# v's products at the first two pairs of the next batch, y's turning and the projections a pair later, output's products at two pairs

## The chip, the core and the metric

The kernel runs on one core of a Trainium2 chip. The metric is the device time of one execution in microseconds. The core's engines each run their own instruction list and meet through semaphores: TensorE (PE, matrix products and transposes into PSUM), VectorE (DVE), ScalarE (ACT), GpSimd (POOL), and SyncE (SP), which issues most of the transfers.

## What is computed

Two layers follow each other on x of shape (8, 256, 512). The change touches the first two blocks of the first layer: a self-attention with 16 heads of 32, and a cross-attention to a context of the same shape. After them come an MLP and a second layer, which stay as they are.

```
ln_out = layernorm(hidden_states, ln1_s, ln1_b)
qkv = ln_out @ w_qkv + b_qkv
q, k, v = jnp.split(qkv, 3, axis=-1)
ctx = merge_heads(attention(split_heads(q), split_heads(k), split_heads(v), ltor_mask))
attn_out = ctx @ w_ao + b_ao
x = hidden_states + attn_out
ln_out = layernorm(x, ln2_s, ln2_b)
q = ln_out @ w_q + b_q
kv = encoder_states @ w_kv + b_kv
k, v = jnp.split(kv, 2, axis=-1)
ctx = merge_heads(attention(split_heads(q), split_heads(k), split_heads(v), cross_mask))
cross_out = ctx @ w_co + b_co
x = x + cross_out
```

with scores = (q k / sqrt(32)) * mask - 10000 * (1 - mask), a softmax over the keys, and the values weighed by it.

## The kernel before

Sixteen batches g = 0 to 15 run through one pipeline: 0 to 7 are the self-attention, 8 to 15 the cross-attention. A batch is cut into eight pairs of heads, u = 0 to 7, and each engine has a function `step` that goes through the pairs and does at each what is written for that number. So the order on an engine is written by hand, and every engine waits at the head of its own list. Each product in full precision is made of three, from a rounded part (`_hi`) and a rest (`_lo`): a projection of the input needs it rounded (GpSimd) and split (VectorE) first.

At pair u of batch g the engines do this, work of batch g + 1 and g - 1 being mixed in:

- TensorE: `scores` of pair u (into one PSUM buffer, so they wait until VectorE has read those of pair u - 1), `turn_probs` of pair u - 2, at some pairs `weigh_v` (it turns the reciprocals of the sums and weighs the values). `turn_x` of g + 1 stands at pair 1, `turn_c` at 2, the four chunks of q and k (`project_qk`, each two tiles of 12 products) at 3, 4, 6 and 7 (`QK_SLOTS`), `project_o` of g - 1 (24 products) at 5, and `project_v` of g + 1 (24 products) behind pair 7.
- VectorE: `mask_scores` of pair u (one product, four sums with maximum), then `bias_v_rows` at 0, `recips` and `scale_cx`, `split_y` at 2, `split_c` at 3, `split_cx` at 4, `split_qk` behind each chunk, `add_res` and `norm_stats` at 5, `normalise` at 6.
- ScalarE: `copy_probs` of pair u - 2, `exps` of pair u, `copy_recip`, `scale_y` at 1, `copy_c` at 2, `round_qk` behind each chunk.
- GpSimd: `round_y`, `round_c`, `round_cx`, `make_rstd`, `bias_res`, in that order once per batch, and the loads of the second block's weights and bias rows between batches 6 and 8.
- SyncE: for each batch the input, then `stack` half 0 (24 small transfers that lay q and k out for the scores, once chunk 1 is split), the store of the batch before, `load_res`, `stack` half 1. Scores 0 to 3 need half 0, scores 4 to 7 half 1.

The projections, the turned x and output all pass through the same two PSUM banks, `ps_p`; a user waits until the one before has been read, as with `qk_lo_made`, `v_made` or `x_made`.

## Time and profile before

| | us |
|---|---|
| median of three runs | 1853.71 (1851.29 to 1854.82) |
| the profiled execution | 1850.48 |
| its span | 1848.6 |
| PE busy in the span | 1614.0 (87%) |
| DVE busy | 1174.4 (64%) |
| ACT busy | 968.4 (52%) |
| POOL busy | 323.6 (18%) |

The first 820 us or so are the two attentions. Shares over the whole span say little about them, since the MLP behind them keeps TensorE full and the others nearly idle; a stretch from the first scores of a batch to those of the next is the unit to read.

### The profile page before, as it was taken

To read this page: it belongs to the slowest core of one execution; us is meant where nothing else is said; L and a number is where in the kernel's file an instruction comes from. 1 tells how busy PE (TensorE), PEld (TensorE's weight loads), DVE (VectorE), ACT (ScalarE), POOL (GpSimd) and SP (SyncE) were. 2 spreads that over 40 slices of the span, in tenths; PEclk is the share of its full clock that TensorE was granted. 3 is DMA by queue.
4 is the path that set the end of the run, shared out by engine and by line. 5 is a ranking of instruction groups with operands and counts; after the bars stand their busy time and mean duration, and the time that the engine had idled before them with its cause. 6 is when DMAs were issued, how large, how long until landed. Compare 5 with 4: busy or idle time off the path is not lost. (4 is left out here: it accounts for less than half of the span.)

```text
span 1848.6 us, 32773 instructions
## 1 busy us (share of the span) xinstructions
PE 1614.0 (87%) x11072; PEld 1111.4 (60%) x11072; DVE 1174.4 (64%) x2301; ACT 968.4 (52%) x2062; POOL 323.6 (18%) x337
## 2 busy tenths in 40 slices
PE   5889989978888898777999999957999899989993
PEld 4777777766777777657888888842333333323320
DVE  5777777787888888664222222327677778768752
ACT  3666666665766666662111111103566666666674
POOL 4011111111111111122222211210102212212212
PEclk9999999989999999978999999977999999999996
DMA  6344444454544444522010112162465546546511
GB/s 208 68 98 104 102 99 102 115 149 115 140 117 116 120 119 108 159 104 85 35 35 35 34 34 66 58 154 71 113 169 141 138 135 161 131 131 168 118 57 59
DMA packets 139696, 197.29 MB, mean 107 GB/s; under 512 B 20432, under 2 KB 72280, under 8 KB 139576
## 3 DMA queue, kind: packets, MB, share of 16 engines
q1 hardware_dynamic: 134136, 180.79, 37.7%
q0 software_dynamic: 3104, 10.49, 1.9%
q10 hardware_dynamic: 2336, 4.46, 0.7%
q8 instruction: 70, 1.15, 0.3%
q14 instruction: 50, 0.41, 0.1%
HBM read 93.75 MB, written 42.73 MB: 74 GB/s over the span
## 5 line engine op out<-in xcount | busy, mean ns | idle before, releaser
L2168 DVE TENSOR_REDUCE style_mx<-style_ps_a 128x2 f32<-128x1024 f32 x256 | 308.9, 1222 | 56.8 <-PE style_ps_a L2397 54.7
L2010 ACT ACTIVATE style_probs<-style_ps_s 128x1024 f32<-128x1024 f32 x256 | 261.7, 1022 | 138.8 <-PE style_ps_s L2421 123.3
L455 ACT ACTIVATE attn_sc<-attn_sc,attn_neg_max 128x256 f32<-128x256 f32 x512 | 254.3, 501 | 98.0 <-DVE attn_neg_max L613 97.0
L613 DVE CUSTOM_DVE_ANT_0 attn_sc<-attn_sc,attn_mask_add 128x256 f32<-128x256 f32 x512 | 222.7, 490 | 18.4 <-DVE attn_sc L602 0.2
L1180 DVE TENSOR_TENSOR mlp_g_lo<-mlp_g,mlp_g_hi 128x512 fp32r<-128x512 f32 x64 | 51.8, 809 | 274.5 <-POOL mlp_g_hi L1068 274.5
L1129 ACT ACTIVATE mlp_g<-mlp_ps_h,mlp_b_col 128x256 f32<-128x256 f32 x128 | 53.8, 472 | 299.6 <-PE mlp_ps_h L1246 299.6
L465 ACT ACTIVATE attn_probs_t<-attn_ps_t 128x1024 f32<-128x1024 f32 x128 | 130.9, 1022 | 134.5 <-PE attn_ps_t L826 133.4
L602 DVE TENSOR_TENSOR attn_sc<-attn_ps_s,attn_mask_mul 128x1024 f32<-128x1024 f32 x128 | 155.6, 1216 | 71.0 <-PE attn_ps_s L814 51.5
L2421 PEld LDWEIGHTS style_ps_s<-style_q_stack,style_k_stack 51*128 51x128 f32 x512 | 48.9, 187 | 240.1 <-ACT style_probs L2010 208.7
L2421 PE MATMUL style_ps_s<-style_q_stack,style_k_stack 51*128 51x512 f32 x512 | 131.1, 508 | 38.3 <-ACT style_probs L2010 24.6
L826 PE MATMUL attn_ps_t<-attn_ident,attn_sc 128*128 128x128 f32 x1024 | 140.1, 282 | 16.3 <-ACT attn_probs_t L465 16.3
L1246 PE MATMUL mlp_ps_h<-mlp_y_hi,mlp_w_hi 128*128 128x256 f32 x512 | 147.0, 287 | 0.0
L1246 PE MATMUL mlp_ps_h<-mlp_y_hi,mlp_w_lo 128*128 128x256 f32 x512 | 145.7, 285 | 0.0
L1246 PE MATMUL mlp_ps_h<-mlp_y_lo,mlp_w_hi 128*128 128x256 f32 x512 | 145.4, 284 | 0.0
L2441 PE MATMUL style_ps_m<-style_probs,style_vv 128*32 128x512 f32 x1024 | 139.3, 617 | 0.0
L2441 PE MATMUL style_ps_d<-style_probs,style_place 128*32 128x512 f32 x1024 | 138.6, 613 | 0.0
L2397 PE MATMUL style_ps_a<-style_k_stack,style_q_stack 49*128 49x512 f32 x512 | 112.3, 434 | 30.0 <-POOL style_ident L1879 17.0
L741 PE MATMUL attn_ps_p<-attn_y_hi,attn_w_hi 128*128 128x256 f32 x384 | 115.0, 300 | 26.1 <-ACT attn_x_ln L434 12.4
L826 PEld LDWEIGHTS attn_ps_t<-attn_ident,attn_sc 128*128 128x128 f32 x1024 | 120.5, 146 | 18.5 <-issue 18.3
L814 PE MATMUL attn_ps_s<-attn_k_stack,attn_q_stack 96*128 96x256 f32 x512 | 90.3, 300 | 25.6 <-DVE attn_sc L602 25.4
L741 PE MATMUL attn_ps_p<-attn_y_hi,attn_w_lo 128*128 128x256 f32 x384 | 110.8, 289 | 0.0
L741 PE MATMUL attn_ps_p<-attn_y_lo,attn_w_hi 128*128 128x256 f32 x384 | 110.5, 288 | 0.0
(212 smaller groups left out, 3454.5 us busy)
## 6 DMA issues: line engine op xcount, KB each, us to landing
attn_q_stack<-attn_qk_hi SPq DMA_DIRECT2D x256, 64.0 KB, 2.1
attn_k_stack<-attn_qk_hi SPq DMA_DIRECT2D x240, 64.0 KB, 2.0
style_qk_rows<-style_qk_hi SPq DMA_DIRECT2D x28, 512.0 KB, 2.8
style_q_stack<-style_qk_rows SPq DMA_DIRECT2D x32, 384.0 KB, 6.8
style_k_stack<-style_qk_rows SPq DMA_DIRECT2D x32, 384.0 KB, 9.2
attn_q_stack<-attn_qk_lo SPq DMA_DIRECT2D x128, 64.0 KB, 2.0
x<-attn_x_res SPq DMA_DIRECT2D x16, 512.0 KB, 3.0
attn_k_stack<-attn_qk_lo SPq DMA_DIRECT2D x120, 64.0 KB, 2.0
```

The costliest lines, as they stand in the source:

```text
L455: nc.scalar.activation(sc[:, u % NS, h, t, :], sc[:, u % NS, h, t, :], ACT.Exp, bias=neg_max[:, u % NS, h, t:t + 1], scale=-1.0, accum_out ...
L465: nc.scalar.activation(probs_t[:, grp % 2, 2 * (u % 2):2 * (u % 2) + 2, :, :], ps_t[:, :, :, :], ACT.Copy).then_inc(probs_made, 1)
L602: nc.vector.tensor_tensor(sc[:, s, :, :, :].rearrange("p h t k -> p h (t k)"), ps_s[:, :, :, :].rearrange("p h t k -> p h (t k)"), mask_mu ...
L613: nc.vector.tensor_tensor_reduce(out=sc[:, s, h, t, :], in0=sc[:, s, h, t, :], in1=mask_add[:, t, :], scale=-1.0, scalar=3e38, op0=ALU.add ...
L741: ins = nc.tensor.matmul(out, l_slice(lhs[a], k), r_slice(rhs[w], k), start=(n == 0), stop=(n == 3 * steps - 1))
L826: ins = nc.tensor.transpose(ps_t[:, h, k, t * P:t * P + P], sc[:, u % NS, h, t, k * P:k * P + P], ident[:, :])
L1246: ins = nc.tensor.matmul(ps_h[:, m % 2, i, :], w[c][:, k, col:col + P], a[par][:, k, :], start=(n == 0), stop=(n == 3 * KT - 1))
L2010: nc.scalar.activation(probs[:, hg % 2, 2 * m:2 * m + 2, i, :], ps_s[:, :, :], ACT.Exp, scale=SCALE).then_inc(exped, 1)
L2168: nc.vector.tensor_reduce(mx[:, 2 * (m % 2) + i, m // 2 % 4::4], ps_a[:, half_of(b, key), :, :], axis=AX.X, op=ALU.max).then_inc(turn_read, 1)
L2397: ins = nc.tensor.matmul(ps_a[:, half_of(b, key), e, :], q_stack[64 * e:64 * e + K_SCORE, p, j, t * P:t * P + P], k_stack[64 * e:64 * e + ...
L2421: ins = nc.tensor.matmul(ps_s[:, e, :], k_stack[64 * e:64 * e + K_MAX, par, j, col:col + P], q_stack[64 * e:64 * e + K_MAX, par, j, :], st ...
L2441: ins = nc.tensor.matmul((ps_m, ps_d)[is_sum][2 * D * h:2 * D * h + 2 * D, :], lhs, probs[:, hg % 2, h, i, :], start=(half == 0 and i == 0 ...
```

## The change

The same instructions are issued in another order; only the slots move.

- `project_v` is called per half: half 0 behind scores 0, half 1 behind scores 1 of the batch that v belongs to, and not behind pair 7 of the batch before. `bias_v_rows` follows at pairs 0 and 1.
- `turn_x`, `scale_y`, `split_y`, `turn_c`, `copy_c`, `split_c` stand one pair later; `normalise` moves from pair 6 to pair 1 of the next batch, `norm_stats` from 5 to 7.
- The q/k chunks stand at pairs 4, 5, 6, 7; chunks 1 and 3 directly behind the scores.
- `project_o` is called per half, at pairs 5 and 6; `add_res` moves to 6.
- GpSimd rounds output's input (`round_cx`) ahead of the context (`round_c`).
- At the two seams: in batch 7 the roundings of the second block's weights stand at pairs 0, 1, 4 and the splits at 1, 2, 5; in the last batch both the rounding and the split of the MLP's first weights stand at pairs 4 to 7 (before: 2 to 5 and 3 to 6).

```
-    QK_SLOTS = (3, 4, 6, 7)
+    QK_SLOTS = (4, 5, 6, 7)
...
             if not first:
                 round_cx(g - 1, isinstance(g, int) and g == 1)
+            if cross_next and not last:
+                round_c(g + 1)
...
-                if u == 1 and not last:
+                if u == 2 and not last:
                     scale_y(g + 1, next_a)
...
-                if reload and u < 3:
-                    round_w(1, u)
+                if reload and u in (0, 1, 4):
+                    round_w(1, min(u, 2))
...
-                if last and 2 <= u < 6:
-                    mlp.round_w(act, u - 2)
+                if last and u >= 4:
+                    mlp.round_w(act, u - 4)
...
+                if u < NT:
+                    if u == 0 and isinstance(g, int) and g == B:
                         dve.wait_ge(rows_loaded[1], 2 * DMA)
-                    bias_v_rows(g, par, second)
+                    bias_v_rows(g, par, u, first or second)
...
+                if u == 1 and not first and not last:
+                    normalise(g + 1)
+                if u == 3 and not last:
                     split_y(g + 1)
...
+                if u == 4 and next_a and not last:
+                    split_c(g + 1)
+                if u == 6 and not first:
+                    add_res(g - 1)
...
+                if more and u == 7:
                     norm_stats(g + 2)
...
-                if last and 3 <= u < 7:
-                    mlp.split_w(dve, u - 3)
+                if last and u >= 4:
+                    mlp.split_w(dve, u - 4)
...
                 scores(g, u, first)
-                if u == 7 and not last:
-                    project_qk(g + 1, 3, next_a)
+                if u in QK_SLOTS[1::2] and not last:
+                    project_qk(g + 1, u - QK_SLOTS[0], next_a)
+                if u < NT:
+                    project_v(g, a, u)
...
+                if u == 2 and not last:
+                    turn_x(g + 1)
...
-                if u == 5 and not first:
-                    if last:
+                if u in (5, 6) and not first:
+                    if u == 5 and last:
                         pe.wait_ge(mlp.y_made, KT)
-                    project_o(g - 1, o_a, None if last else NQK * g + NQK + 3)
...
-            if not last:
-                project_v(g + 1, next_a)
```

TensorE at the top of the self-attention's loop, before (`ps_s` are scores, `ps_t` turned probabilities, `ps_r` turned reciprocals, `ps_c` weighed values, `ps_p` projections):

```order
L889 ISA
L811 REGISTER_ALU
L814 MATMUL attn_ps_s<-attn_k_stack,attn_q_stack 128x256 x4
L820 ISA
L826 MATMUL attn_ps_t<-attn_ident,attn_sc 128x128 x8
L832 ISA
L834 REGISTER_ALU
L836 MATMUL attn_ps_r<-attn_ident,attn_recip_b 128x128 x2
L847 MATMUL attn_ps_c<-attn_probs_t,attn_v 32x256 x8
```

The same place now, as far as the first three of a half's twelve products:

```order
L885 ISA
L808 REGISTER_ALU
L811 MATMUL attn_ps_s<-attn_k_stack,attn_q_stack 128x256 x4
L788 REGISTER_ALU
L739 MATMUL attn_ps_p<-attn_w_hi,attn_y_hi 128x512
L739 MATMUL attn_ps_p<-attn_w_hi,attn_y_lo 128x512
L739 MATMUL attn_ps_p<-attn_w_lo,attn_y_hi 128x512
```

Twelve products of v have come between the scores of pair 0 and the turned probabilities; another twelve stand behind the scores of pair 1.

ScalarE around the scaling of y (L426) in the same loop, before: the last exponentials of pair 1, the scaling, the copy at pair 2.

```order
L455 ACTIVATE attn_sc,attn_sums<-attn_sc,attn_neg_max 128x256
L425 ISA
L426 ACTIVATE attn_x_ln<-attn_ps_p,attn_lnb_59,attn_lns_57 128x256 x4
L464 ISA
L465 ACTIVATE attn_probs_t<-attn_ps_t 128x1024
```

Now: the last exponentials and the copy of reciprocals of pair 2, the scaling, the copy at pair 3.

```order
L455 ACTIVATE attn_sc,attn_sums<-attn_sc,attn_neg_max 128x256
L469 REGISTER_ALU
L472 ACTIVATE attn_recip_t<-attn_ps_r 128x256
L425 ISA
L426 ACTIVATE attn_x_ln<-attn_ps_p,attn_lnb_59,attn_lns_57 128x256 x4
L464 ISA
L465 ACTIVATE attn_probs_t<-attn_ps_t 128x1024
```

One more copy of turned probabilities, a pair's exponentials and a copy of reciprocals stand ahead of the scaling.

## Rows read from the trace of the kernel before

**Rows 1.** Busy time by stretch; stretch, length, busy us (instructions), clock, DMA share, GB/s.

```profile
core 0: us, PE busy (x) PEld busy (x) DVE busy (x) ACT busy (x) POOL busy (x), PEclk, DMA share, GB/s
275.17:321.10 45.93, 41.93 (x321) 35.01 (x320) 35.71 (x104) 30.38 (x88) 5.37 (x5) 1.00 0.42 102
```

**Rows 2.** Timeline, TensorE: first scores of batches 2, 7, 9 and 15.

```profile
132.15 0.52 PE L814 MATMUL attn_ps_s<-attn_k_stack,attn_q_stack 96*128 96x256 f32 x3
...
367.23 0.64 PE L814 MATMUL attn_ps_s<-attn_k_stack,attn_q_stack 96*128 96x256 f32 x4
...
477.39 0.64 PE L814 MATMUL attn_ps_s<-attn_k_stack,attn_q_stack 96*128 96x256 f32 x4
...
767.40 0.64 PE L814 MATMUL attn_ps_s<-attn_k_stack,attn_q_stack 96*128 96x256 f32 x4
```

**Rows 3.** Timeline, TensorE, batch 5: output, scores, turning, reciprocals, a q/k chunk, scores.

```profile
298.72 0.50 PE L741 MATMUL attn_ps_p<-attn_wo_hi,attn_cx_hi 128*128 128x512 f32 x1
...
304.43 0.64 PE L814 MATMUL attn_ps_s<-attn_k_stack,attn_q_stack 96*128 96x256 f32 x4
304.91 1.04 PE L826 MATMUL attn_ps_t<-attn_ident,attn_sc 128*128 128x128 f32 x8
305.78 0.38 PE L836 MATMUL attn_ps_r<-attn_ident,attn_recip_b 128*128 128x128 f32 x2
...
307.09 0.39 PE L741 MATMUL attn_ps_p<-attn_y_hi,attn_w_hi 128*128 128x256 f32 x1
...
310.07 0.64 PE L814 MATMUL attn_ps_s<-attn_k_stack,attn_q_stack 96*128 96x256 f32 x4
```

**Rows 4.** Timeline, VectorE, batch 5: mask of pair 4, chunk 1's splits, next pair 0.

```profile
293.62 1.22 DVE L602 TENSOR_TENSOR attn_sc<-attn_ps_s,attn_mask_mul 128x1024 f32<-128x1024 f32 x1
...
298.19 0.88 DVE L570 SCALAR_TENSOR_TENSOR attn_qk_lo<-attn_ps_p,attn_bqk,attn_qk_hi 128x256 fp32r<-128x256 f32 x2 [0.60 <-ACT attn_qk_hi L445]
...
321.78 1.22 DVE L602 TENSOR_TENSOR attn_sc<-attn_ps_s,attn_mask_mul 128x1024 f32<-128x1024 f32 x1 [5.29 <-PE attn_ps_s L814]
```

**Rows 5.** Timeline, ScalarE, batch 5: exponentials, scaling of y, copy, exponentials (first of four).

```profile
282.10 0.51 ACT L455 ACTIVATE attn_sc<-attn_sc,attn_neg_max 128x256 f32<-128x256 f32 x1 [0.69 <-DVE attn_neg_max L613]
...
284.09 1.91 ACT L426 ACTIVATE attn_x_ln<-attn_ps_p,attn_lnb,attn_lns 128x256 f32<-128x256 f32 x4
...
314.49 1.02 ACT L465 ACTIVATE attn_probs_t<-attn_ps_t 128x1024 f32<-128x1024 f32 x1 [0.40 <-PE attn_ps_t L826]
315.41 0.50 ACT L455 ACTIVATE attn_sc<-attn_sc,attn_neg_max 128x256 f32<-128x256 f32 x1
```

**Rows 6.** Timeline, GpSimd (batches 5 and 11) and VectorE (batch 11): roundings and maxima.

```profile
286.14 1.05 POOL L318 TENSOR_SCALAR attn_y_hi<-attn_x_ln 128x1024 fp32r<-128x1024 f32 x1 [8.31 <-ACT attn_x_ln L426]
...
590.48 1.32 POOL L327 TENSOR_SCALAR attn_c_hi<-attn_x_ln 128x1024 fp32r<-128x1024 f32 x1 [3.05 <-ACT attn_x_ln L434]
...
590.47 0.42 DVE L613 CUSTOM_DVE_ANT_0 attn_sc<-attn_sc,attn_mask_add 128x256 f32<-128x256 f32 x1
...
590.82 1.25 DVE L613 CUSTOM_DVE_ANT_0 attn_sc<-attn_sc,attn_mask_add 128x256 f32<-128x256 f32 x1
```

**Rows 7.** SyncE's issues in the timeline (batch 6's stacking); median landing from the page.

```profile
299.13 2.52 SPq L187 DMA_DIRECT2D attn_q_stack<-attn_qk_hi  x4
...
331.12 2.52 SPq L187 DMA_DIRECT2D attn_k_stack<-attn_qk_lo  x4
...
attn_k_stack<-attn_qk_lo SPq DMA_DIRECT2D x120, 64.0 KB, 2.0
```

**Rows 8.** Timeline: bias sum, weight rounding, v's bias, masks 4 and 7 of batch 15.

```profile
321.61 2.37 POOL L332 TENSOR_TENSOR attn_x_res<-attn_x_res,attn_bo_row 128x1024 f32<-128x1024 f32 x1 [16.42 <-DMA attn_x_res<-in_x]
...
376.62 1.91 ACT L419 ACTIVATE attn_w_hi<-attn_w_raw 128x2048 fp32r<-128x2048 f32 x1 [3.69 <-DMA attn_w_raw<-in_w_qkv]
...
433.99 1.29 DVE L580 TENSOR_TENSOR attn_v<-attn_ps_p,attn_bv_row 128x512 f32<-128x512 f32 x2 [3.88 <-DMA attn_bo_row<-in_b_o]
...
794.74 1.22 DVE L602 TENSOR_TENSOR attn_sc<-attn_ps_s,attn_mask_mul 128x1024 f32<-128x1024 f32 x1
...
812.71 1.22 DVE L602 TENSOR_TENSOR attn_sc<-attn_ps_s,attn_mask_mul 128x1024 f32<-128x1024 f32 x1
```

More of the change, by code:

```diff
@@ L398, in gpsimd @@
         round_y(G - 1)
+        round_cx(G - 3)
         round_c(G - 1)
-        round_cx(G - 3)
         mlp.make_rstd(pool, 0)
@@ L488, in step @@
             for u in range(PAIRS):
-                if u == 7 and not last:
-                    round_qk(g + 1, 3, next_a)
+                if u in QK_SLOTS[1::2] and not last:
+                    round_qk(g + 1, u - QK_SLOTS[0], next_a)
                 if u >= 2:
@@ L573, in split_qk, with bias_v_rows @@
                 ).then_inc(qk_lo_made, 1)
-        def bias_v_rows(g, par, first=False):
-            if not first:
+        def bias_v_rows(g, par, j, first=False):
+            if j == 0 and not first:
                 dve.wait_ge(pv_summed, GROUPS * (g - 1))
-            for j in range(NT):
-                dve.wait_ge(v_summed, NT * g + j + 1)
-                nc.vector.tensor_tensor(v[:, par, j, :], ps_p[:, j, :], bv_row[:, :], ALU.add
-                                        ).then_inc(v_made, 1)
+            dve.wait_ge(v_summed, NT * g + j + 1)
+            nc.vector.tensor_tensor(v[:, par, j, :], ps_p[:, j, :], bv_row[:, :], ALU.add
+                                    ).then_inc(v_made, 1)
         def make_mask(n, scored_before):
@@ L668, in step @@
                 mask_scores(g, u, first, a)
-                if u == 0 and not first:
-                    if isinstance(g, int) and g == B:
+                if u < NT:
+                    if u == 0 and isinstance(g, int) and g == B:
                         dve.wait_ge(rows_loaded[1], 2 * DMA)
-                    bias_v_rows(g, par, second)
-                if u == QK_SLOTS[3] and not last:
-                    split_qk(g + 1, 3, next_a)
+                    bias_v_rows(g, par, u, first or second)
+                if u in QK_SLOTS[1::2] and not last:
+                    split_qk(g + 1, u - QK_SLOTS[0], next_a)
                 if u == 1 and not first:
@@ L785, in project_qk, with project_v, project_o @@
                        lambda a, k: a[:, k, :], KT, qk_summed)
-        def project_v(g, a):
+        def project_v(g, a, j):
             src = (c_hi, c_lo) if a else (y_hi, y_lo)
             pe.wait_ge(w_lo_made, 4 * a + 3)
-            for j in range(NT):
-                pe.wait_ge(qk_lo_made, NQK * g + NQK - 1 + j)
-                passes(ps_p[:, j, :], src, (w_hi, w_lo), lambda a, k: a[:, k, j * P:j * P + P],
-                       lambda w, k: w[:, k, 2 * H:3 * H], KT, v_summed)
-        def project_o(g, a, left=None):
-            pe.wait_ge(w_lo_made, 4 * a + 4)
-            pe.wait_ge(cx_lo_made, g + 1)
-            for j in range(NT):
-                if left is not None:
-                    pe.wait_ge(qk_lo_made, left + j)
-                passes(ps_p[:, j, :], (cx_hi, cx_lo), (wo_hi, wo_lo),
-                       lambda a, k: a[:, k, j * P:j * P + P], lambda w, k: w[:, k, :],
-                       KT, o_summed)
+            pe.wait_ge(qk_lo_made, NQK * g + NQK - 1 + j)
+            passes(ps_p[:, j, :], src, (w_hi, w_lo), lambda a, k: a[:, k, j * P:j * P + P],
+                   lambda w, k: w[:, k, 2 * H:3 * H], KT, v_summed)
+        def project_o(g, a, j, left=None):
+            if j == 0:
+                pe.wait_ge(w_lo_made, 4 * a + 4)
+                pe.wait_ge(cx_lo_made, g + 1)
+            if left is not None:
+                pe.wait_ge(qk_lo_made, left + j)
+            passes(ps_p[:, j, :], (cx_hi, cx_lo), (wo_hi, wo_lo),
+                   lambda a, k: a[:, k, j * P:j * P + P], lambda w, k: w[:, k, :],
+                   KT, o_summed)
         def scores(g, u, first=False):
@@ L855, in tensor, with step @@
             project_qk(0, c, 0)
-        project_v(0, 0)
-        def step(g, par, next_a, o_a, first=False, last=False):
+        def step(g, par, a, next_a, o_a, first=False, last=False):
             for u in range(PAIRS):
                 scores(g, u, first)
-                if u == 7 and not last:
-                    project_qk(g + 1, 3, next_a)
+                if u in QK_SLOTS[1::2] and not last:
+                    project_qk(g + 1, u - QK_SLOTS[0], next_a)
+                if u < NT:
+                    project_v(g, a, u)
                 if u >= 2:
@@ L867, in step @@
                     turn_probs(g - 1, PAIRS - 2 + u)
-                if u == 1 and not last:
-                    turn_x(g + 1)
-                if u == 1 and last:
-                    pe.wait_ge(v_made, NT * G)
-                    mlp.turn_x(pe, 0)
                 if u in (0, 2) and not first:
@@ L906, in tensor @@
         pe.wait_ge(x_made, NT * (G - 1))
-        project_o(G - 1, 1)
+        for j in range(NT):
+            project_o(G - 1, 1, j)
     self.sync, self.gpsimd, self.scalar, self.vector, self.tensor = sync, gpsimd, scalar, vector, tensor
```

59 lines of the change are left out of this document (26 added, 33 removed).

## The prediction

> **What bounds the kernel now.** I read the busy shares by stretch first, then the timeline of one batch engine by engine, then the transfer queue. From the first scores of one batch to those of the next the kernel takes 47.0 us in the steady self-attention batches ((367.23 − 132.15)/5) and 48.3 us in the steady cross-attention batches ((767.40 − 477.39)/6) [rows 2]. One of them, taken as the pattern, lasted 45.93 us at full clock; TensorE was busy for 41.9 of it, VectorE for 35.7, ScalarE for 30.4 [rows 1]. So no engine is full: each pair of heads passes scores (TensorE), mask and maximum (VectorE), exponentials (ScalarE) and turning (TensorE), and the extra work of a batch stands between the pairs in fixed order. The one large hole of VectorE is at the start of a batch: 5.29 us until pair 0's scores, since the last chunk of q and k and both halves of v stand ahead of them on TensorE [rows 4].
>
> The pieces I use, from starts to next starts: scores 0.48, turning a pair 0.87, reciprocals with values 1.31, one q/k chunk 2.98, output's 24 products 5.71, so a half of output or of v (12 products of the same shape) 2.86 [rows 3]. On ScalarE: copy of turned probabilities 0.92, a pair's exponentials 1.99, scaling y 1.91 [rows 5]; for the copy of reciprocals I put 0.26, an estimate, a quarter of the 1.02, as it has a quarter of the elements.
>
> **The change, part by part.** No product, copy or transfer is added or taken away. v's halves (5.72 us) leave the end of a batch and stand behind scores 0 and scores 1 of the next; turning x, scaling y, rounding and splitting it and the first three q/k chunks come one pair later; output's halves stand behind pairs 5 and 6. What has to be worked out is the loop that carries from one batch to the next. I count from T, the start of VectorE's mask of pair 4, just behind the split of y.
>
> *T to the second chunk.* Chunk 0 now stands at pair 4, behind the same mask, exponentials and copy of reciprocals as chunk 1 before; there the splits ended at 298.19 + 0.88 − 293.62 = 5.4 after the mask began, and the first one 0.44 sooner [rows 4]. Chunk 1 now follows scores 5 at once and needs that first split: TensorE, ready at about 4, waits until 5.1.
>
> *TensorE in order from 5.1.* Chunk 1 2.98, turning 0.87, half of output 2.86, scores 0.48, turning 0.87, values 1.31, half of output 2.86, chunk 2 2.98, scores 0.48, chunk 3 2.98, turning 0.87: 19.5, so 24.6. The splits and residual sums between these have their inputs in time.
>
> *A new wait on the stacking.* Scores 0 need the first half of the stacked q and k. Its 24 transfers start when chunk 1 is split: 5.1 + 2.98 and about 1.05 for a rounding and a split (an estimate from the 0.44 of a split) = 9.15. Four take 2.52 to issue, so the last starts 23 × 0.63 = 14.5 later and lands 2.0 after that [rows 7]: 25.7. Before, v's products covered this. Now TensorE waits 1.1, and behind it stand scores 0 and v.
>
> *From scores 0 to the split of y.* TensorE: scores, half of v, turning, values, scores, half of v, turning = 9.73, to 35.4, and 0.2 for the last products to drain. ScalarE then has copy, exponentials of pair 1, copy, exponentials of pair 2, reciprocals, scaling of y: 0.92 + 1.99 + 0.92 + 1.99 + 0.26 + 1.91 = 7.99, without a pause: 43.6. GpSimd's rounding takes 1.05 [rows 6] and some 0.15 to start: 44.8. VectorE is then free, having waited.
>
> *Rounding against splitting.* Before, output's inputs came complete only after y had been rounded and split. Now they are complete ahead of that, so GpSimd's rounding of them starts at about 44.85 and ends at 45.9, right when VectorE wants to split y. The trace shows what such a meeting costs: the third maximum of a pair took 1.25 us instead of 0.42, when GpSimd had begun a rounding 0.34 before it and had 0.98 to go [rows 6]; it lost 0.83, or the rest less 0.15. Here 0.9 remains, so the split loses 0.75. With its own 1.2 (an estimate, the 1.22 of VectorE's product of equal size [rows 4]) it ends at 47.0. The rule for this is in the Trainium skill, page SBUF — State Buffer, section Who interferes with whom: an instruction of VectorE with two SBUF inputs and one of GpSimd that reads SBUF shut each other out, and the one that was issued first keeps the port. By that rule the split is held, as the row has it; were it not, the loop would be 46.25, the second rival below.
>
> *Steady self batches.* 47.0 without disturbance stands against 45.9 for the pattern batch and 47.0 on the mean. What disturbs the mean by 1.1 (short stretches at half clock and GpSimd's bias sum falling on a mask) may or may not stay; I take half, 47.6, so +0.6 × 5 = **+3**. Ends: 46.35 each (−3.3) and 48.2 (+6).
>
> *Steady cross batches.* The split of the context (1.2) and the 0.83 of the held maximum now lie between T and the first split of chunk 0, where ScalarE had kept VectorE waiting 0.60 anyway [rows 4, 6]: + 1.4 and so 48.4; stretched transfers I put at 0.3. 48.7 against 48.3 gives **+2.5** over six; ends 48.15 (−1) and 49.6 (+8).
>
> *Batches 7 and 8.* GpSimd's bias sum starts 22.5 after the first stacking transfer (321.61 − 299.13 [rows 7, 8]). Before, that was 0.5 after scores 0; now scores 0 follow the landing, and it is 22.5 − 16.5 = 6.0 after. Behind it on GpSimd's queue stand the loads of the second block's weights and of its bias rows, for which ScalarE waited 3.69 and VectorE 3.88 [rows 8]. Both come about 5.5 later against scores 0; ScalarE arrives 2 later too, VectorE does not. That is 3.5 + 5.5, or 9; one of three weight roundings (1.91 [rows 8]) leaves the path to y, and later slack takes part. I take **+4**, with 0 and +9 as ends.
>
> *The last batch.* Before, ScalarE rounded a block of the MLP's weights one pair ahead of VectorE's split of it, and masks 4 to 7 started 17.97 apart in all (812.71 − 794.74 [rows 8]). Now both stand at the same pair: exponentials end about 3.8 after a mask began (4.6 to the first split of chunk 1 [rows 4], less 0.5 for its rounding and 0.26 for the copy of reciprocals), then 1.91, then the split of about 2.2 (an estimate from 512 × 4 elements against 1024 in 1.22, less overlap): 7.9 a pair, 23.7 over three, +5.7. Its start may come 1.3 sooner. **+4.5**, ends 0 and +8. *The first batch:* v's bias sum no longer delays the first mask: **−1**, ends −3 and +1.
>
> Sum: 3 + 2.5 + 4 + 4.5 − 1 = +13. The profiled execution took 1850.48 (span 1848.6 and 1.9 around it), 3.2 under the median of 1853.71. So 1863.5 for such an execution and **1866.7, say 1867, for the median**. All low ends together are −7.3, all high ends +32: 1846 to 1886.
>
> **Rivals.** *Evening out pays (faster).* If ScalarE's run behind scores 0 is not the last, because the turning of pair 7 comes before 35 or the copies overlap it, only the transfer queue is left: the second half's last transfer was issued 32.0 + 1.9 after the first half's first and landed 2.0 later, 36 in all [rows 7]. With scores 4 waiting for that and 0.7 to the mask, the loop is 9.2 + 36 + 0.7 = 45.9, and 46.5 where TensorE gets to chunk 0 late. Five times −0.5, six cross batches at 47.7 (−3.6), first −1, the seams even: 1847. For it speaks VectorE's 5.29, which is removed; against it the 19 us from scores 0 to y, which contain v now and did not before. It decides at 0.6 us a batch.
>
> *GpSimd is held, not VectorE.* If the split of y wins the port, 0.75 × 11 = 8 goes: 1859, still slower. Against it: GpSimd passes from one rounding to the next without VectorE's wait on it.
>
> *The clock falls more often (slower still).* TensorE is through with pair 3 at about 41.5 and then idles until the second stacking half lands, at 45; chunks 0 and 1 come right behind. The pattern batch had full clock [rows 1]; if chunk 0 ran at half, 2.98 more, of which 1.1 has slack: 1.9 × 10, 1886.
>
> *It cancels.* The hole at the start closes and opens elsewhere at the same length, without the loops' 5.5 and the seams' 8.5: 1853, the same.
>
> **How the numbers follow.** The sum as worked 0.45, GpSimd held 0.13, clock 0.07, cancelling 0.13, evening out 0.22. About 0.2%, 3.7 us, is what can be told from no change. Faster: 0.22 and a little of the cancelling, 0.24; same: most of the cancelling and the edges of its neighbours, 0.16; slower 0.60. The range runs from the faster rival to the slower one.
>
> **What would show it.** In the changed profile: the wait of VectorE for scores 0 gone, but TensorE's scores 0 of each batch starting within 0.2 us of the landing of its first stacking half, 16 to 17 us after its first transfer; ScalarE without a pause from the copy of pair 7 to the scaling of y; the split of y lasting about 2 us with GpSimd's rounding of output's input beside it; VectorE's wait for the bias rows in batch 8 at 8 us or more; ScalarE's wait for the weights in batch 7 at 6 or more; masks 4 to 7 of the last batch 23 to 24 apart. Steady batches under 46.5 would make it wrong from the loop on; seams that stay as they are would leave it 8 too high.

## The result and the profile after

The changed kernel takes 1903.03 us (median of 4, 1899.27 to 1905.61), the kernel before beside it 1854.26: a ratio of 1.0271, 95% interval 1.0254 to 1.0288. It is slower, as forecast, but by 49 us and not 13, and beyond the range. The profiled span went from 1848.6 to 1900.8, so 52 us have to be found.

Busy time by stretch, first of the kernel before, then of the changed one (columns as in [rows 1]). The stretches run from first scores to first scores: batches 0 to 2, 2 to 7 (steady self), 7 to 9, 9 to 15 (steady cross), and 15 to the end.

```profile
39.10:132.10 93.00, 77.51 (x565) 66.30 (x564) 70.84 (x206) 58.33 (x172) 12.12 (x20) 0.94 0.36 81
132.10:367.20 235.10, 213.34 (x1601) 179.14 (x1601) 182.78 (x520) 152.12 (x440) 27.24 (x25) 0.98 0.42 105
367.20:477.40 110.20, 89.57 (x658) 75.56 (x657) 86.98 (x218) 69.42 (x184) 20.41 (x18) 0.92 0.54 143
477.40:767.40 290.00, 258.73 (x1970) 216.42 (x1968) 236.12 (x643) 187.49 (x540) 44.85 (x36) 0.99 0.45 114
767.40:1848.60 1081.20, 952.31 (x6157) 553.00 (x6155) 580.27 (x693) 486.96 (x709) 206.86 (x214) 0.94 0.37 99
```

```profile
35.50:137.60 102.10, 82.50 (x564) 69.59 (x564) 72.56 (x206) 58.29 (x171) 13.77 (x20) 0.87 0.32 71
137.60:382.70 245.10, 214.78 (x1600) 180.09 (x1601) 180.82 (x519) 151.57 (x439) 27.39 (x25) 0.96 0.40 99
382.70:502.50 119.80, 92.31 (x656) 78.19 (x656) 84.75 (x221) 70.49 (x192) 18.79 (x20) 0.88 0.52 135
502.50:808.90 306.40, 263.73 (x1968) 222.58 (x1968) 235.52 (x638) 187.84 (x536) 41.69 (x37) 0.96 0.41 106
808.90:1900.80 1091.90, 957.92 (x6180) 557.72 (x6180) 585.88 (x701) 487.96 (x715) 204.64 (x214) 0.94 0.37 100
```

Batch 0 starts 3.6 earlier and the first two batches lose 9.1; the self batches go from 47.0 to 49.0 us each, batches 7 and 8 together lose 9.6, the cross batches go from 48.3 to 51.1, and from batch 15 on 10.7 are lost. The clock is lower in each of the first four stretches. Over the whole span no engine has more instructions than before.

TensorE in the timeline of batch 5 of the changed kernel (start, us, then the idle time before and what ended it): scores 0, scores 4, the turning behind, and the products of values.

```profile
286.44 0.74 PE L811 MATMUL attn_ps_s<-attn_k_stack,attn_q_stack 96*128 96x256 f32 x4 [1.54 <-DMA attn_k_stack<-attn_qk_lo]
...
305.61 0.74 PE L811 MATMUL attn_ps_s<-attn_k_stack,attn_q_stack 96*128 96x256 f32 x4 [3.31 <-DMA attn_k_stack<-attn_qk_lo]
306.18 1.77 PE L823 MATMUL attn_ps_t<-attn_ident,attn_sc 128*128 128x128 f32 x8
...
308.31 1.74 PE L844 MATMUL attn_ps_c<-attn_probs_t,attn_v 128*32 128x256 f32 x16
309.99 0.39 PE L739 MATMUL attn_ps_p<-attn_y_hi,attn_w_hi 128*128 128x256 f32 x1
```

SyncE's transfers for it: half 0, the store, the residual, half 1, and half 0 of the next batch.

```profile
269.56 2.52 SPq L187 DMA_DIRECT2D attn_q_stack<-attn_qk_hi  x4
...
285.17 0.41 SPq L204 DMA_DIRECT2D x<-attn_x_res  x1
288.11 0.39 SPq L199 DMA_DIRECT2D attn_x_res<-in_x  x1
288.70 2.55 SPq L187 DMA_DIRECT2D attn_q_stack<-attn_qk_hi  x4
...
301.52 2.51 SPq L187 DMA_DIRECT2D attn_k_stack<-attn_qk_lo  x4
317.75 1.24 SPq L187 DMA_DIRECT2D attn_q_stack<-attn_qk_hi  x2
```

Both halves are awaited now: scores 0 start 16.9 after the first transfer of half 0, scores 4 as half 1 lands, and from scores 4 to the next batch's first transfer 12.1 pass (317.75 − 305.61); 36.1 of queue (305.61 − 269.56) and 12.1 are the 48.2 of this batch. So it is in all five self batches; in the cross batches scores 0 are awaited in all six, scores 4 in three. Before, scores 0 came 4 to 6 us and scores 4 1 to 5 us behind the landing. Behind the 3.31 of idle time TensorE was granted half its clock, 1.2 of 2.4 GHz: turning a pair took 1.77 and not 1.04, the products of values 1.74 and not 1.07, so chunk 0 began 2.2 after y was split. In the row of that stretch the granted clock is the 0.50 behind POOL:

```profile
306.40:309.60 3.20, 3.20 (x23) 2.17 (x24) 3.06 (x5) 1.92 (x6) 0.36 (x1) 0.50 0.12 10
```

Each of the five steady self batches has such a stretch, four of them behind scores 4 and batch 2 behind scores 0; before it was three of them.

ScalarE, GpSimd and VectorE on the way to y's split and on to chunk 1, batch 5:

```profile
302.50 1.91 ACT L426 ACTIVATE attn_x_ln<-attn_ps_p,attn_lnb,attn_lns 128x256 f32<-128x256 f32 x4
...
304.55 1.19 POOL L318 TENSOR_SCALAR attn_y_hi<-attn_x_ln 128x1024 fp32r<-128x1024 f32 x1 [9.88 <-ACT attn_x_ln L426]
305.71 1.05 POOL L343 TENSOR_SCALAR attn_cx_hi<-attn_cx 128x1024 fp32r<-128x1024 f32 x1
...
305.78 2.06 DVE L556 TENSOR_TENSOR attn_y_lo<-attn_x_ln,attn_y_hi 128x1024 fp32r<-128x1024 f32 x1 [0.60 <-POOL attn_y_hi L318]
307.76 1.21 DVE L601 TENSOR_TENSOR attn_sc<-attn_ps_s,attn_mask_mul 128x1024 f32<-128x1024 f32 x1
...
312.33 0.48 DVE L570 SCALAR_TENSOR_TENSOR attn_qk_lo<-attn_ps_p,attn_bqk,attn_qk_hi 128x256 fp32r<-128x256 f32 x1 [0.60 <-ACT attn_qk_hi L445]
```

The last two are T of the prediction, the mask of pair 4, and the first split of chunk 0, for which chunk 1 waits. It ended at 312.81; TensorE began chunk 1 at 313.44, with no idle time ahead of it since scores 4.

Seams, in the order batch 7 (weights), batch 8 (v's bias row), batch 15 (scores 4; masks 4 and 7); they answer to [rows 8].

```profile
397.35 1.91 ACT L419 ACTIVATE attn_w_hi<-attn_w_raw 128x2048 fp32r<-128x2048 f32 x1 [6.85 <-DMA attn_w_raw<-in_w_qkv]
...
458.05 0.69 DVE L579 TENSOR_TENSOR attn_v<-attn_ps_p,attn_bv_row 128x512 f32<-128x512 f32 x1 [10.07 <-DMA attn_bo_row<-in_b_o]
...
834.96 1.22 PE L811 MATMUL attn_ps_s<-attn_k_stack,attn_q_stack 96*128 96x256 f32 x4 [10.18 <-DMA attn_k_stack<-attn_qk_lo]
...
839.31 1.21 DVE L601 TENSOR_TENSOR attn_sc<-attn_ps_s,attn_mask_mul 128x1024 f32<-128x1024 f32 x1
...
863.80 1.22 DVE L601 TENSOR_TENSOR attn_sc<-attn_ps_s,attn_mask_mul 128x1024 f32<-128x1024 f32 x1
```

### The profile page after: what moved, and what is told of

Read it like the earlier page. It is cut to its first block and busy times, and to the rows that moved or that the text cites. A ratio compares the mean times of both kernels' runs of the same rounds, so it can differ in the third digit from the quotient of the medians.

```text
span 1900.8 us, 32761 instructions
## 1 busy us (share of the span) xinstructions
PE 1628.1 (86%) x11072; PEld 1124.3 (59%) x11072; DVE 1174.6 (62%) x2301; ACT 969.8 (51%) x2062; POOL 315.7 (17%) x337
## 5 line engine op out<-in xcount | busy, mean ns | idle before, releaser
L612 DVE CUSTOM_DVE_ANT_0 attn_sc<-attn_sc,attn_mask_add 128x256 f32<-128x256 f32 x512 | 205.6, 457 | 19.1 <-DVE attn_sc L601 1.1
L1126 ACT ACTIVATE mlp_g<-mlp_ps_h,mlp_b_col 128x256 f32<-128x256 f32 x128 | 53.7, 471 | 297.3 <-PE mlp_ps_h L1243 297.3
L823 PE MATMUL attn_ps_t<-attn_ident,attn_sc 128*128 128x128 f32 x1024 | 145.0, 289 | 25.6 <-ACT attn_probs_t L465 25.6
L823 PEld LDWEIGHTS attn_ps_t<-attn_ident,attn_sc 128*128 128x128 f32 x1024 | 125.4, 149 | 33.6 <-issue 29.3
L2394 PE MATMUL style_ps_a<-style_k_stack,style_q_stack 49*128 49x512 f32 x512 | 112.2, 433 | 31.4 <-POOL style_ident L1876 18.4
L445 ACT ACTIVATE attn_qk_hi<-attn_ps_p,attn_bqk 128x256 fp32r<-128x256 f32 x128 | 59.4, 471 | 150.8 <-PE attn_ps_p L739 150.7
L811 PEld LDWEIGHTS attn_ps_s<-attn_k_stack,attn_q_stack 96*128 96x128 f32 x512 | 73.7, 198 | 96.0 <-DMA attn_k_stack<-attn_qk_lo 37.1
L739 PE MATMUL attn_ps_p<-attn_y_hi,attn_w_hi 128*128 128x256 f32 x384 | 112.1, 292 | 12.9 <-DVE attn_y_lo L556 6.2
```

The costliest lines, as they stand in the source:

```text
L612: nc.vector.tensor_tensor_reduce(out=sc[:, s, h, t, :], in0=sc[:, s, h, t, :], in1=mask_add[:, t, :], scale=-1.0, scalar=3e38, op0=ALU.add ...
L811: ins = nc.tensor.matmul(ps_s[:, h, t, :], q_stack[0:3 * HD, 2 * u + h, t * P:t * P + P], k_stack[0:3 * HD, 2 * u + h, :], start=True, sto ...
L823: ins = nc.tensor.transpose(ps_t[:, h, k, t * P:t * P + P], sc[:, u % NS, h, t, k * P:k * P + P], ident[:, :])
L2394: ins = nc.tensor.matmul(ps_a[:, half_of(b, key), e, :], q_stack[64 * e:64 * e + K_SCORE, p, j, t * P:t * P + P], k_stack[64 * e:64 * e + ...
```

## The experiments

Ratios are against the kernel before, run on the same chip; the changed kernel has 1.0271.

**First: which part, and which loop.** Theory A: the transfer queue sets the pace. B: the loop on record. C: the half clock.

e1_store_later:

```
-stack(0, g + 1); store(g - 1); wait stored; load_res(g); stack(1, g + 1)
+stack(0, g + 1); stack(1, g + 1); store(g - 1); wait stored; load_res(g)
```

> The changed kernel with one thing else: SyncE issues both stacking halves in a row, and the store of the batch before with its 3 us wait and the load of the next residual only behind them. The second half is then held by the split of its last chunk alone, which in the changed kernel ends 3.4 us before the first of its transfers (285.24 against 288.7 in batch 5). Theory A (the loop that sets the pace is the transfer queue: landing of the second half, scores 4, products of values, chunk 0, chunk 1, its split, 48 transfers): scores 4 come 3 us earlier in each batch, the self batches fall from 49.0 to 46.5 to 47.5, the cross batches from 51.1 to 48.5 to 49.5, the whole to 1870 to 1885 us. Theory B (the loop is the one on record: scores 0, v, ScalarE's run, the split of y): no change, 1898 to 1906, since y's split does not wait for the store. Theory C (TensorE at half clock behind the new waits is what is lost): the stretches behind scores 4 go, about 1 us a batch, 1885 to 1893.

1976.05 us, 1.0655 (1.0611 to 1.0698): every theory missed. The residual now lands late, and GpSimd's bias sum, which waits for it, stands ahead of the rounding of y (the y of batch 6):

```profile
322.55 2.35 POOL L332 TENSOR_TENSOR attn_x_res<-attn_x_res,attn_bo_row 128x1024 f32<-128x1024 f32 x1 [19.20 <-DMA attn_x_res<-in_x]
324.87 1.05 POOL L318 TENSOR_SCALAR attn_y_hi<-attn_x_ln 128x1024 fp32r<-128x1024 f32 x1
```

So y's loop ran through the queue as a whole. The run made its own limit and decides nothing between A and B.

e2_v_back and e3_v_only, the two halves of the change apart:

```
 # e2: the changed kernel
-if u < NT: project_v(g, a, u)
+behind pair 7: project_v(g + 1, next_a, 0 and 1)
 # e3: the kernel before
-behind pair 7: project_v(g + 1, next_a)
+if u < NT: project_v(g, a, u)
 # and in batch 7 the weights' roundings and splits at the pairs where the change has them
```

> The changed kernel with v's products back at the end of the batch before (both of them behind chunk 3) and their bias at pair 0; turning, projections and output's products stay where the change put them. Theory A: scores 0 move behind v by some 4.5 us, but scores 4 still wait for the same landing of the second half, and chunk 0 still stands behind them: the same pace, 1893 to 1910 us. Theory B (v's 5.1 us between scores 0 and the split of y are the loss): the loop is shorter by most of it, 1 to 2 us a batch, 1875 to 1890.

> The kernel before with v's products alone moved to pairs 0 and 1 of the next batch; turning stays at pair 1 (behind v's second half), the chunks at pairs 3, 4, 6 and 7, output's products in one step. The reload of v's weights comes as late as in the changed kernel, since it waits for v. Theory A: chunk 0 is ahead of scores 4 again, so 7.5 us and not 12.2 lie between scores 4 and the next stacking half, and the transfer queue does not bind; scores 0 start up to 5 us earlier than before: 1835 to 1858 us. Theory B: v lies between scores 0 and the split of y as in the changed kernel, one pair earlier: 1870 to 1895. Of the changed kernel's 10 us in batches 7 and 8 some 6 to 10 stay under either.

e2: 1915.97, 1.0355 (1.0327 to 1.0383). e3: 1842.99, 0.9951 (0.9925 to 0.9977). v's move alone is a gain of 10 us (six executions, 1837.9 to 1851.4); with the rest of the change in place it still is one of 13 (1916 to 1903). What costs 60 (1843 to 1903) is the other part, the turning, chunks and output's products later. B, which blamed v, falls. A had e3 right, but not that e2 would be slower than the changed kernel.

x2_k_gpsimd:

```
-SyncE: 24 transfers of q and k a half
+SyncE: 12 of q a half; GpSimd, behind round_cx and behind make_rstd: 12 of k
```

> The changed kernel with k's 12 transfers of each stacking half issued by GpSimd and q's 12 by SyncE, each queue with its own semaphore: a half takes about 7 us to issue and not 14.5. GpSimd's issues stand behind the rounding of output's input. Theory A: no score waits for a landing any more, the next loop sets the pace, 45.5 to 47 us in the self batches, and the whole is 1850 to 1875 us. Theory B: no change in the loop, 1895 to 1905. Theory C: as A, but only if the half-clock stretches go with the waits; if they stay, 1880 to 1890.

1888.18, 1.0194 (1.0165 to 1.0223). No steady scores wait for a landing, yet the self batches take 48.3 and the cross batches 51.4. GpSimd's issues and its later bias sum fell on a maximum of VectorE, 4.01 long where others take 0.42:

```profile
656.63 2.12 POOL L187 DMA_DIRECT2D attn_k_stack<-attn_qk_lo  x4
658.76 2.39 POOL L331 TENSOR_TENSOR attn_x_res<-attn_x_res,attn_bo_row 128x1024 f32<-128x1024 f32 x1
...
657.43 4.01 DVE L628 CUSTOM_DVE_ANT_0 attn_sc<-attn_sc,attn_mask_add 128x256 f32<-128x256 f32 x1
```

A's range, 1850 to 1875, is missed, and C's for half-clock stretches that stay, 1880 to 1890, holds the time (the clock was 0.96 and 0.94 in the steady stretches). But the run has a cost of its own, so it settles neither. Theory D was formed from e3: the order on the engines, pairs 4 to 7 overfull and the pairs before them empty.

**Second: the queue without that cost.**

```
 # t1 (changed kernel), t2 (kernel before)
-blocks = ((qk_hi, qk_lo, qk_hi), (qk_hi, qk_hi, qk_lo))[kind]
+blocks = ((qk_hi, qk_lo), (qk_hi, qk_hi))[kind]
```

> The changed kernel with two of the three blocks of the scores (q_hi k_hi and q_lo k_hi; q_hi k_lo is left out, so the scores are less exact): 16 transfers in a stacking half and not 24, so a half takes about 9.8 us to issue and not 14.7, nothing else is moved. The score products keep their columns and so their time. Theory A (the transfer queue, closed through scores 4 and chunk 0, sets the pace since the change): scores 0 and 4 come 4.9 and up to 9.8 us earlier by the queue, the next loop sets the pace, self batches 46.0 to 47.0 and not 49.0, cross batches 48 to 49.5 and not 51.1, the whole 1862 to 1880 us. Theory D (the order on the engines is what got worse: nothing but scores and a turn at pair 3, then the four chunks and output's products in pairs 4 to 7, where TensorE holds the others; the waits for landings only stand where TensorE would wait anyway): self batches stay over 48, cross over 50, 1888 to 1903 us.

> The kernel before with the same two of three blocks (q_hi k_lo left out), as the control. There scores 0 and 4 come 2 to 6 us behind the landings, so a queue that is shorter by a third changes nothing in the steady batches under A and D: 1846 to 1856 us; the first batch and batch 15, where scores do wait for a landing, may give 2 to 6 us.

t1: 1865.25, 1.0071 (1.0057 to 1.0086), t2: 1838.81, 0.9939 (0.9919 to 0.9958). The total of t1 is A's, its steady batches are not: 48.2 and 50.1. The control fell too, by 13, most of it in batches 7 and 8. Between the two 26 us are left of the 49, so by this pair the queue is about half of the loss. The products over fewer rows cost something in both: pairs of the changed kernel that took 5.6 and 8.4 us took 5.8 and 8.8.

e1b_bias_later, e1 with its own limit taken away:

```
 round_y(g + 1); round_cx(g - 1)
+bias_res(g - 1)
 make_rstd(g + 2)
-bias_res(g)
```

> The run with the store behind both stacking halves once more, with GpSimd's bias of the residual (which there stood behind the late load and ahead of the rounding of y) moved behind the rounding of output's input of the next step; v's bias row of batch 8 gets a semaphore of its own for that, so some of that batch's 10 us go too. Theory A: scores 4 wait for a landing that comes 3.4 us earlier; self batches 47 to 48, cross 49 to 50.5, 1870 to 1890 us. Theory D: steady batches as in the changed kernel (49.0, 51.1), 1890 to 1900 by the seam alone.

1919.39, 1.0372 (1.0357 to 1.0387). In the self batches scores 4 came 0.8 to 2.0 behind the landing now, and the quiet ones (the shortest) still took 48.2: 31.4 from scores 0 to the next half 0, and 16.8 until that has landed. So a second loop of the same length lies beside A's, theory E. In the cross batches, 53.7 on the mean, GpSimd's sum met the maxima ahead of the splits for the chunks:

```profile
687.39 2.53 POOL L333 TENSOR_TENSOR attn_x_res<-attn_x_res,attn_bo_row 128x1024 f32<-128x1024 f32 x1
...
687.63 2.58 DVE L617 CUSTOM_DVE_ANT_0 attn_sc<-attn_sc,attn_mask_add 128x256 f32<-128x256 f32 x1
```

b1_v_seams, a version meant to beat both:

```
 # on e3
+load_bv() ahead of bias_res(7), with its own semaphore
+load_w(0), load_w(1) ahead of bias_res(6)
+project_v(15) behind pair 7 of batch 14
```

> The kernel before with v's products alone moved (1843 us), and its three seams mended: v's bias row of the second attention is loaded ahead of GpSimd's bias of the residual (8.8 us of waiting in batch 8), the weights for q and k of the second attention a little earlier (6.7 us and what follows in batch 7), and the last batch takes its v at the end of batch 14 as before (17.5 us between scores 3 and 4 there, 13.3 in the kernel before). A and D alike: 1818 to 1832 us, steady batches as in the run with v alone.

1837.9, 0.9921 (0.9906 to 0.9936): better than both kernels, by less than expected. Batches 7 and 8 went from 111.9 to 100.9; v's products ahead of batch 15 lengthened batch 14 by most of what they saved behind it.

**Third: pieces of E.**

```
 # f1: turn_x, scale_y at pair 1, split_y at 2, normalise(g + 1) at 0
 # g1, VectorE at pair 4
-split_cx(g - 1); split_c(g + 1)
+split_c(g + 1); split_cx(g - 1)
 # x6, GpSimd
+pool.wait_ge(y_lo_made, g + 2)
 round_cx(g - 1)
 # e4
-if u in (5, 6): project_o(g - 1, o_a, u - 5)
+if u == 5: project_o(g - 1, o_a, 0 and 1)
```

> The changed kernel with y's turning, scaling, rounding and split one pair earlier again (pairs 1 and 2, behind v's second half; the normalisation at pair 0), chunks still at pairs 4 to 7. Theory E (the loop is scores 0, ScalarE's run up to the scaling of y, its rounding and split, chunk 0, chunk 1 and its split, 14.7 us of transfers and 2.0 of landing, scores 0; y is scaled a pair later since the change, which is most of its 48.2 us): chunk 0 no longer waits for y but stands in TensorE's order behind the products of values at pair 4, about 1.1 us earlier; self batches 47 to 48 and not 49.0, cross batches 49 to 50 and not 51.1, the whole 1880 to 1893 us. Were the queue alone the limit (theory A, through the second half's landing), about the same: 36 us of queue and 11.1 of engines. If only the four chunks in a row cost (theory D): no change, 1898 to 1906.

> The changed kernel with one pair of VectorE's instructions exchanged at pair 4: the split of the context ahead of the split of output's input, 1.2 us each. Theory E: in the cross batches chunk 1 waits for the context's split (1.9 us of idle TensorE ahead of it, and 3.4 us at half clock behind), so the first transfer comes 1.2 us earlier, or up to 2.7 if the half clock goes too: cross batches 48.4 to 49.9 and not 51.1, self batches unchanged at 49.0, the whole 1885 to 1896 us. Theory A: the second half's landing holds the cross batches as well, 1898 to 1904.

> The changed kernel with GpSimd's rounding of output's input held until the split of y is done, so that the split of y runs 1.2 us and not 2.05. The prediction on record puts this lock into the loop with 0.75 us a batch: 1890 to 1896 us. Theories A and E: the split of y ends 2.2 us before TensorE comes to chunk 0 where scores 4 wait for a landing, so it gives nothing there and 0.8 us in a few batches: 1898 to 1904 us.

> The changed kernel with output's products in one step again (both halves at pair 5; the sum on VectorE stays at pair 6). They stand behind chunk 1 and ahead of chunk 2, so the first half's transfers do not see them: under A and E no change, 1896 to 1910 us. Theory D (pairs 4 to 7 are overfull and output's two steps are part of it): 3 us move from pair 6 to pair 5, the sum of both stays, no change either unless VectorE's sum at pair 6 holds chunk 2 less, 1890 to 1903.

f1: 1899.9, 1.0271 (1.0246 to 1.0295), no change: with y early both halves are awaited again, 12.1 to 12.5 from scores 4 to the next transfer in self batches 3, 5 and 6. g1: 1898.54, 1.0249 (1.022 to 1.0278), no change that can be told (self and cross stretches 245.1 and 306.2 against 245.1 and 306.4), and E's reading of the cross batches was wrong. The row of TensorE had named it: chunk 1 waits for the split of chunk 0, and that stands behind both exchanged splits (changed kernel, batch 13; VectorE, then TensorE).

```profile
733.42 1.22 DVE L638 TENSOR_TENSOR attn_cx_lo<-attn_cx,attn_cx_hi 128x1024 fp32r<-128x1024 f32 x1
734.56 1.21 DVE L561 TENSOR_TENSOR attn_c_lo<-attn_x_ln,attn_c_hi 128x1024 fp32r<-128x1024 f32 x1
735.69 0.86 DVE L570 SCALAR_TENSOR_TENSOR attn_qk_lo<-attn_ps_p,attn_bqk,attn_qk_hi 128x256 fp32r<-128x256 f32 x2
...
736.22 0.45 PE L739 MATMUL attn_ps_p<-attn_c_hi,attn_w_hi 128*128 128x256 f32 x1 [1.91 <-DVE attn_qk_lo L570]
```

x6: 1895.55, 1.0264 (1.0217 to 1.031). The median lies in the range for the loop on record, 1890 to 1896, but the ratio does not tell it from the changed kernel; its one profile has y's split at 1.23 and 1.0 less in each cross batch and 0.2 in each self batch, where the record had 0.75 in both. e4: 1908.88, 1.0317 (1.0293 to 1.0341): output in two steps is no part of the loss, it saves 6.

**Fourth: both landings at once.** h1 (changed kernel), h2 (before), h3 (b1) give each half two semaphores:

```
-for kind: for r: for i in range(4): transfer -> stacked[half]
+for p in (0, 1): for kind: for r: for i in (2p, 2p + 1): transfer -> stacked[half][p]
-scores(u): if u % 4 == 0: wait stacked[u // 4]
+scores(u): if u % 4 < 2: wait stacked[u // 4][u % 4]
 # r1: the changed kernel
+load_bv() ahead of bias_res(7), with its own semaphore
```

> The changed kernel with the same 24 transfers of each stacking half in another order: first the 12 that fill the heads of pairs 0 and 2 (4 and 6), then the 12 of pairs 1 and 3, each twelve with its own semaphore, so that scores 0 and scores 4 wait for 12 transfers and not 24 (some 7.3 us less), scores 1 and 5 for the rest. Theories A and E together (two loops of 48.1 us side by side, both closed through a landing): both fall by up to 7 us, and what is next, TensorE's order, sets the pace: self batches 45.5 to 47 and not 49.0, cross batches 47.5 to 49.5 and not 51.1, first half-clock stretches behind the waits gone, the whole 1850 to 1872 us. Theory D (the engines' order at pairs 4 to 7 sets the pace already): self over 48, cross over 50, 1885 to 1903 us.

> The kernel before with the same order of the transfers. Its scores 0 and 4 come 2 to 6 us behind the landings in the steady batches, so under every theory these keep 47.0 and 48.3 us; the first batch and batch 15, where scores wait for a landing, may give 1 to 5 us: 1845 to 1855 us.

> The run with v's products alone moved and the seams mended (1838 us) with the same order of the transfers. Its scores 0 come 0.1 us behind the landing in every batch, so theory E expects the pace to fall from 46.0 and 47.2 to 44 to 45.5 and 45.5 to 46.5 us: 1812 to 1830 us. Theory D: as before, 1832 to 1840.

> The changed kernel with v's bias row of the second attention loaded ahead of GpSimd's bias of the residual, with a semaphore of its own, so that batch 8's first bias of v need not wait 10.1 us for both rows. If that wait is the seam: batches 7 and 8 together 110 to 114 us and not 119.8, the whole 1893 to 1898 us. If the weights of batch 7 hold batch 8 anyway: 1899 to 1903 us.

h1: 1881.75, 1.0142 (1.012 to 1.0164). h2: 1850.73, 0.9982 (0.9969 to 0.9996). h3: 1815.9, 0.9788 (0.9769 to 0.9807). r1: 1895.49, 1.0221 (1.0201 to 1.0241). The landings are 21 us of the loss, v's bias row 7.5 (batches 7 and 8: 112.1). h1 lies between both theories: from batch 2 to 14 every score comes 1.3 us or more behind its landing, and what is left is 48.1 and 50.0, D's figures. Its control h2 gained 3 us, and 31 are left between the two. h3 is the fastest of all, 38 us under the kernel before; it is in E's range and below D's: in b1 scores 0 of batches 1 to 14 start within 0.1 of the landing, in h3 1.5 or more behind it.

n1_heads_turn and z1_last_batch:

```
 # n1: h1 with f1's turning and r1's load
 # z1: r1, and for batch 15
+project_v(15) behind pair 7 of batch 14
-last section: turn 2, scale 2, split y 3, round 4 to 7, split w 4 to 7
+last section: turn 1, scale 1, split y 2, round 2 to 5, split w 3 to 6
```

> The changed kernel with three things of earlier runs together: the transfers in two dozens by heads, y turned, scaled, rounded and split a pair earlier, v's bias row loaded early (the last is worth 7.5 us by its own run). Theory E in its last form (with the landings out of the way, chunk 0 waits for y, which is scaled a pair later since the change, and TensorE runs at half clock behind that wait): self batches 45 to 46.5 and not 48.1, cross batches 47 to 48.5 and not 50.0, the whole 1838 to 1860 us. Theory D (the four chunks in a row and output's products cost the rest): nothing but the seam, 1870 to 1876 us.

> The changed kernel with v's bias row loaded early (1895.5 us) and its last batch as in the kernel before: v's products at the end of batch 14, the turning of the last section's input at pair 1, its weights' roundings at pairs 2 to 5 and their splits a pair behind them. If the last batch's own order is the tail's 10.7 us: 1884 to 1891 us. If the weights' loads and the second half's landing hold it in any order: 1893 to 1898 us.

n1: 1875.23, 1.0125 (1.0108 to 1.0142): D's range, E's last form falls. z1: 1892.88, 1.0213 (1.0193 to 1.0232), 2.6 under r1, between its two ranges and not told apart from r1 by the ratios. The stretch behind batch 14 fell from 1093.3 to 1084.7, but batch 14, which holds v's products there, rose from 50.0 to 56.7. Steady stretches of n1, then of h3. h3 differs from it by the chunks at pairs 3, 4, 6, 7, output in one step, the context's turning and split, the normalisation and its statistics and the residual sum at the pairs of the kernel before, GpSimd's order of roundings, the seams and the last batch:

```profile
129.00:367.80 238.80, 215.13 (x1601) 180.21 (x1600) 185.35 (x521) 153.76 (x440) 27.32 (x25) 0.95 0.42 102
477.90:775.00 297.10, 263.89 (x1972) 222.31 (x1969) 240.84 (x640) 192.07 (x541) 42.44 (x38) 0.95 0.44 111
```

```profile
126.60:348.80 222.20, 205.41 (x1604) 174.34 (x1601) 186.82 (x522) 151.81 (x440) 28.81 (x27) 1.00 0.45 111
445.10:729.00 283.90, 259.21 (x1996) 220.02 (x1995) 241.10 (x655) 192.27 (x550) 45.11 (x36) 0.99 0.48 121
```

Of the 16.6 us between the self stretches 9.7 are TensorE's busy time for the same products, at 0.95 and 1.00 of the clock; the other 6.9 are idle time. Where it sits is seen in the distances of one self batch's scores (pair 0 to 1, 1 to 2, ... 7 to the next 0), from TensorE's rows:

```
before, batch 5      2.7  3.7  3.5  6.6  5.6  7.2  5.6 11.0   sum 45.9
changed, batch 5     5.6  4.2  4.5  4.9  7.4  7.3  8.4  5.9   sum 48.2
n1, batch 6          5.5  7.2  2.7  4.1  8.5  7.3  8.4  4.1   sum 47.8
h3, batch 5          6.3  6.6  2.7  5.9  5.6  7.2  5.6  4.1   sum 44.0
```

With the chunks at pairs 4 to 7 three pairs take 7.3 to 8.5, and the pairs before them, which hold few products, are not shorter by as much: they wait for VectorE and ScalarE. With chunk 0 at pair 3 it fills such a wait. Counted from T, h1 takes 24.3 to 25.6 to the next scores 0 in every steady batch, with no landing awaited (the sum had 24.6 for TensorE's order alone); h3, where chunk 0 stands ahead of T, takes 20.6 in all but batch 14. From scores 0 to T h3 takes only about 1.5 more in a quiet self batch (23.5 to 24.2 against 22.0 to 22.6). That the chunks in a row, and not h3's other differences, make this is argued from the rows; output in one step alone cost time (e4).

## Why the prediction was right in direction and wrong in size

| term | forecast | measured |
|---|---|---|
| first batches, up to batch 2 | −1 | +5.5 |
| five self batches | +3 | +10 |
| batches 7 and 8 | +4 | +9.6 |
| six cross batches | +2.5 | +16.4 |
| from batch 15 on | +4.5 | +10.7 |

The sum is 39 too low, 21 of it in the steady batches.

**From scores 0 to the split of y**, and **Rounding against splitting**: held in batch 5. From scores 0 to T 21.3 us passed (286.44 to 307.76) as worked out, and y's split took 2.06 with GpSimd's rounding starting 0.07 ahead of it, so its 1.2 came 0.85 late. The page SBUF — State Buffer of the Trainium skill, section Who interferes with whom, says that the side issued first keeps the shared port; these rows agree. That the loop is longer by the 0.75 entered for it is not shown: with the split undisturbed (x6) a self batch was 0.2 shorter and a cross batch 1.0.

**A new wait on the stacking**, **Steady self batches** and **The clock falls more often**: the step that failed. The mechanism held (scores 0 in every steady batch within 0.2 of the landing), the size did not: from T to scores 0 26.9 and not 25.7. And it was taken for half 0 alone. That scores 4 wait for half 1 stood only in the rivals: in Evening out, with 9.2 + 0.7 from there to the next transfers, and in The clock falls more often, which had the place right and got 0.07. Measured were 12.1 and not 9.9. TensorE, idle for 3.31 ahead of scores 4, turned a pair, the reciprocals and the values at half clock, which cost 0.73 + 0.26 + 0.67, about 1.7 (1.77, 0.64 and 1.74 against 1.04, 0.38 and 1.07).

Not all of the 1.7 lengthens the batch. Without it the loop through half 1 would be 46.5. But the first split of chunk 0 ended 5.05 after T, where 5.1 were worked out, and would still hold chunk 1 until then; chunk 1 began 0.6 later. So the batch would be about 47.6, an estimate from these rows. Of the 1.2 between T and scores 0 that is half. The rest is 0.4 from the end of chunk 1 to the first transfer (1.44, 1.05 worked out) and 0.3 of the transfers (16.9, 16.55). The forecast batch was 47.0 and 0.6 for disturbances. A quiet one took 48.2 and the mean was 0.8 above it, so most of what was missed is in the loop and not in the disturbances.

The Trainium skill, page TensorE: Matmul & The Clock Gate, section HAM oscillation — how this bites in real kernels, describes a kernel that waits for a transfer in each tile and starts each tile on the low clock; the trace agrees. There is a reservation: in h1 the landings are no longer awaited and the clock stays at 0.95 and 0.97, as TensorE idles there for other engines.

**Steady cross batches**: the same step, with another wait ahead of it. A quiet batch took 50.2 where 48.4 were worked out. In batch 13 chunk 1 began 6.4 after T (736.22 − 729.84), as worked out (5.1 + 1.4), with TensorE idle for 1.91 until chunk 0's split. Then it took 4.5 and not 3.0, most of it at half clock: 1.5 of the 1.8. On the mean 0.9 of disturbances came on top, 0.3 had been entered.

**Batches 7 and 8**: mechanism right (6.85 for the weights, 10.07 for the rows; at least 6 and 8 were named), size just beyond the upper end, 9.6 against +9. r1 shows that 7.5 of it is the rows.

**The last batch**: masks 4 and 7 stood 24.5 apart, 23.7 forecast. But mask 4 came 30.4 after the batch's first scores (839.31 − 808.9) and not 27.3 as before (794.74 − 767.40), 3.1 later where 1.3 sooner was entered. v's two halves (2 × 2.86 by [rows 3]) now stand inside that stretch, and the prediction left them out there. With v alone moved the stretch behind batch 14 is 1090.6 too (e3, its slowest execution). At the start the prediction entered only −1 for them, and there the two landings awaited in batches 1 and 2 took back the 3.6 of the earlier start: with h1 the first two batches fall from 102.1 to 93.9. Why batch 14 and the stretch behind it together take 1141.4 in z1 and 1130.3 in the kernel before stays open.

**Which cause has how much**: landings 21 us (h1; 18 against its control), v's bias row 7.5 (r1), v's move itself a gain of 10 to 13 (e3, e2). n1, with neither landings nor row to wait for, is still 23 slower than the kernel before and 59 slower than h3. Against the profile of the kernel before, its own has 11 more in the steady batches and 12 more behind batch 14, and starts 5 earlier. The order of pairs 4 to 7, with the clock that goes with it, is what the rows name for the steady part; no run changed that order alone, so it is argued. The clock's share alone was not tried, since nothing here sets it.

## What to carry to other kernels

Take a change of several moves apart before running it as one: here a move that gains 10 us went in with one that costs 60. Where several loops are of nearly the same length (here 48.2 through the second landing, 48.2 through the first, 47 to 48 through the engines' order), taking away any one wait shows nothing, so shorten all of them in one run and see what is left. Price idle time of TensorE with the half clock behind it, and order small transfers so that the first consumer waits for the fewest: that order, with two semaphores instead of one, made h3 of b1, 22 us less. Where no landing was awaited it gave little: 3 us on the kernel before (h2).

## What the runs showed of the hardware that was not expected

A maximum of VectorE that started 1.3 us ahead of GpSimd's sum took 4.01 us and ended 0.3 behind it (x2): so it was held while GpSimd still issued four transfers. The two maxima ahead of it, beside the same issues, took 0.42; what made the difference stays open.

Score products over 64 rows took as long as over 96 (median 277 to 278 ns against 282 to 283 for one), but pairs grew by 0.2 to 0.4 us, and TensorE's busy time for the self batches from 214.8 to 222.9; why was not tried.
